# Rotary cross-attention: moments of x ahead of the first rotation, key-block buffer cleared and first filled during the projections

### What does this kernel compute?

```python
x = x + _L0_xattn_ref(_layernorm(x), ctx_1024, pos, pos, Wq, Wkv, Wout, bout)

def _L0_xattn_ref(x, ctx, pos_map, ctx_pos_map, Wq, Wkv, Wout, bout):   # 32 heads of 8
    q = (x @ Wq).reshape(b, n, 32, 8)
    k, v = split(ctx @ Wkv, 2)
    q, k = apply_axial_rope(q, pos_map), apply_axial_rope(k, ctx_pos_map)
    w = softmax(einsum('bqhd,bkhd->bhqk', q, k) / sqrt(8))
    return einsum('bhqk,bkhd->bqhd', w, v).reshape(b, n, 256) @ Wout + bout
```

### What was edited?

In the projections' part VectorE takes the moments of all of x before it rotates the first keys; the scaling of x stays behind that rotation. Its waits for the weights and for the rotation factors move or go. `nmax` and `kz` are allocated for both parts. GpSimd clears both in the projections' part, once x is scaled; the sync engine, once `kz` is clear and four fills of `kT` are out, loads the first five groups of key blocks there. The attention's part loads from the sixth group on. Its TensorE waits no more for the clearings, its VectorE for that of `nmax` only.

```diff
@@ -41,6 +41,7 @@
 A_STACK = P // A_GROUP
 A_BASE = 10000.0
 A_KSLOTS = 5
+A_NSLOTS = 3
 
 B_HEADS, B_KV, B_HD, B_BASE = 32, 8, 64, 150000.0
 B_PAIRS = B_HEADS // 2
@@ -297,6 +298,9 @@
 
         a.qT, a.kT = (a.sb("a_" + n, [P, A_GROUPS, TOK], F32R) for n in ("qT", "kT"))
         a.v = a.sb("a_v", [P, TILES, DIM])
+        a.nmax = a.sb("a_nmax", [P, A_NSLOTS, TPB, P], F32R)
+        a.kz = a.sb("a_kz", [P, A_KSLOTS, A_GROUP, SEQ], F32R)
+        a.s_nzero, a.s_kzero = a.sem("a_nzero"), a.sem("a_kzero")
         rope_projections(nc, m, a)
         rope_attention(nc, m, a)
 
@@ -431,9 +435,6 @@
 
             @block.vector
             def _(dve):
-                dve.wait_ge(m.s_a_weights, 64)
-                dve.wait_ge(m.s_rot, 1)
-
                 def rotate(b, n):
 
                     for i in range(TPB):
@@ -450,10 +451,12 @@
                         dve.wait_ge(s_rest, 2 * (b - 1) + n + 1)
                     dve.tensor_tensor(rotated[:, n, :], mul[:, n, 0, :], mul[:, n, 1, :], ALU.add).then_inc(s_r, 1)
 
+                dve.wait_ge(m.s_x, 16)
+                layernorm_variance(dve, ln, lambda i: m.x[:, i, :], 0)
+                dve.wait_ge(m.s_rot, 1)
                 dve.wait_ge(s_kv_ps, 1)
                 rotate(0, 0)
-                dve.wait_ge(m.s_x, 16)
-                vector_layernorm(dve, ln, lambda i: m.x[:, i, :], lambda i: h[:, i, :], 0)
+                layernorm_result(dve, ln, lambda i: m.x[:, i, :], lambda i: h[:, i, :], 0)
                 dve.wait_ge(s_q_ps, 1)
                 rotate(0, 1)
                 for b in range(1, BATCH):
@@ -462,17 +465,37 @@
                     dve.wait_ge(s_q_ps, b + 1)
                     rotate(b, 1)
 
+            @block.sync
+            def _(sp):
+                sp.wait_ge(a.s_kzero, 1)
+                sp.wait_ge(s_rT, FILLS)
+                for n in range(A_KSLOTS):
+                    load_key_blocks(sp, m, a, n)
+
             @block.gpsimd
             def _(pool):
                 pool.memset(stacked[:, :, :, BLOCKS - 1, :].rearrange("p n o e -> p (n o) e").bitcast(F32), 0.0).then_inc(s_zero, 1)
                 pool.wait_ge(s_zero, 1)
                 pool.memset(stacked[:, 0, :, BLOCKS - 1, 0:1].bitcast(F32), 1.0).then_inc(s_zero, 1)
                 gpsimd_rstd(pool, ln, m, 0)
+                pool.wait_ge(ln.done, TILES)
+                pool.memset(a.kz[:].bitcast(F32), 0.0).then_inc(a.s_kzero, 1)
+                pool.memset(a.nmax[:].bitcast(F32), 0.0).then_inc(a.s_nzero, 1)
                 for b in range(BATCH):
                     for n in range(2):
                         pool.wait_ge(s_rounded, 2 * b + n + 1)
                         pool.tensor_tensor(stacked[:, n, :, REST[n], :], rotated[:, n, :].rearrange("p (o e) -> p o e", e=A_HD),
                                            stacked[:, n, :, 0, :].bitcast(F32), ALU.subtract).then_inc(s_rest, 1)
+
+
+def load_key_blocks(sp, m, a, n):
+
+
+    b, g = divmod(n, A_GROUPS)
+    for c in range(A_GROUP):
+        at = slice(c * A_STACK, (c + 1) * A_STACK)
+        sp.dma_start(a.kz[at, n % A_KSLOTS, c, :].bitcast(F32), a.kT[at, g, b * SEQ:(b + 1) * SEQ].bitcast(F32))\
+            .then_inc(m.s_a_kz[n % A_KSLOTS], 16)
 
 
 def rope_attention(nc, m, a):
@@ -484,13 +507,12 @@
     AT_TURN, AT_SCORE, AT_VALUES = 6, 9, 15
     STEPS = HEADS + AT_VALUES + 16
     WIDE = TPB * SEQ
-    PSLOTS, QSLOTS, NSLOTS, KSLOTS = 8, 3, 3, A_KSLOTS
+    PSLOTS, QSLOTS, NSLOTS, KSLOTS = 8, 3, A_NSLOTS, A_KSLOTS
     MAXROW = 3 * A_HD
     with ExitStack() as stack:
         t = Memory(nc, stack)
-        nmax = t.sb("a_nmax", [P, NSLOTS, TPB, P], F32R)
+        nmax, kz = a.nmax, a.kz
         qm = t.sb("a_qm", [P, QSLOTS, SEQ], F32R)
-        kz = t.sb("a_kz", [P, KSLOTS, A_GROUP, SEQ], F32R)
         s_kz = m.s_a_kz
         vaug = t.sb("a_vaug", [P, 2, TPB, A_HEADS, A_STACK])
         prob = t.sb("a_prob", [P, PSLOTS, WIDE])
@@ -517,18 +539,12 @@
             b, r = divmod(s - lag - (HEADS // BATCH - A_GROUP + AT_VALUES), A_HEADS)
             return b if r == 0 and 0 <= b < BATCH else None
 
-        s_kzero = t.sem("a_kzero")
         with nc.Block() as block:
             @block.sync
             def _(sp):
-                sp.wait_ge(s_kzero, 1)
-                for n in range(GROUPS):
-                    b, g = divmod(n, A_GROUPS)
-                    if n >= KSLOTS:
-                        sp.wait_ge(s_score, A_GROUP * (n - KSLOTS + 1))
-                    for c in range(A_GROUP):
-                        at = slice(c * A_STACK, (c + 1) * A_STACK)
-                        sp.dma_start(kz[at, n % KSLOTS, c, :].bitcast(F32), a.kT[at, g, b * SEQ:(b + 1) * SEQ].bitcast(F32)).then_inc(s_kz[n % KSLOTS], 16)
+                for n in range(KSLOTS, GROUPS):
+                    sp.wait_ge(s_score, A_GROUP * (n - KSLOTS + 1))
+                    load_key_blocks(sp, m, a, n)
 
             @block.tensor
             def _(pe):
@@ -623,7 +639,6 @@
                     mm.then_inc(s_y, 1)
                     free.append((s_x, b + 1))
 
-                pe.wait_ge(s_zero, 3)
                 for s in range(STEPS):
                     u, h = s, s - AT_SCORE
                     scores(u if u < HEADS else None, h if 0 <= h < HEADS else None)
@@ -641,7 +656,7 @@
 
             @block.vector
             def _(dve):
-                dve.wait_ge(s_zero, 3)
+                dve.wait_ge(a.s_nzero, 1)
 
                 def normalise(b, i):
 
@@ -707,15 +722,13 @@
 
             @block.gpsimd
             def _(pool):
-                pool.memset(nmax[:].bitcast(F32), 0.0).then_inc(s_zero, 1)
                 pool.memset(vaug[:], 0.0).then_inc(s_zero, 1)
-                pool.memset(kz[:].bitcast(F32), 0.0).then_inc(s_kzero, 1)
-                pool.wait_ge(s_zero, 2)
+                pool.wait_ge(s_zero, 1)
                 for j in range(2):
                     ones = vaug[:, :, :, :, :].rearrange("p s t (g j c) e -> p (s t g) j c e", j=2, c=A_GROUP)
                     last = pool.memset(ones[:, :, j, :, j * 2 * A_HD + A_HD], 1.0)
                 last.then_inc(s_zero, 1)
-                pool.wait_ge(s_zero, 3)
+                pool.wait_ge(s_zero, 2)
                 for b in range(BATCH):
                     if b >= 2:
                         pool.wait_ge(s_pv, (b - 1) * A_GROUPS)
```

### What did one profiled run look like?

How to read it: one execution, slowest core, us unless ns; L and a number is a source line. 1 busy time by engine, 2 the same in 40 slices (tenths; PEclk the granted TensorE clock), 3 DMA queues, 4 the chain that set the end, 5 groups by cost and what they waited for, 6 DMA issues and landing times. The chain is left out here.

```text
span 1429.2 us, 22649 instructions
## 1 busy us (share of the span) xinstructions
PE 1277.6 (89%) x8184; PEld 1022.5 (72%) x8184; DVE 714.3 (50%) x1562; ACT 659.1 (46%) x1667; POOL 522.0 (37%) x499
## 2 busy tenths in 40 slices
PE   4679993689999999968999999988999997999997
PEld 3556661457766667647888888877989986778885
DVE  4356655454655645436333333385555555733335
ACT  2646661245545545543344343355555552343432
POOL 1320003344434434323455555313222231355544
PEclk8979996999999999997999999999999997999999
DMA  6011101000000000014111111000000001243422
GB/s 225 1 38 33 32 20 45 1 1 2 1 1 1 2 1 1 2 55 138 45 44 44 44 46 42 1 20 1 1 1 2 1 1 56 81 122 104 120 83 89
DMA packets 43326, 55.21 MB, mean 39 GB/s; under 512 B 6592, under 2 KB 36032, under 8 KB 42976
## 3 DMA queue, kind: packets, MB, share of 16 engines
q1 hardware_dynamic: 43232, 53.97, 12.6%
HBM read 48.58 MB, written 1.18 MB: 35 GB/s over the span
## 5 line engine op out<-in xcount | busy, mean ns | idle before, releaser
L103 PE MATMUL ps<-c_hT,c_w_parts 128*128 128x512 f32 x768 | 182.5, 394 | 0.6 <-DVEq L1366 0.6
L103 PEld LDWEIGHTS ps<-c_hT,c_w_parts 128*128 128x128 f32 x768 | 144.0, 190 | 29.4 <-issue 0.7
L103 PE MATMUL ps<-e_hT,e_up 128*128 128x512 f32 x576 | 140.8, 397 | 0.1
L1774 POOL TENSOR_TENSOR d_prob<-d_prob,d_inv 128x512 f32<-128x512 f32 x64 | 66.7, 1042 | 174.4 <-DVE d_inv L1736 174.1
L1422 POOL TENSOR_TENSOR c_act<-c_hidden,c_act 128x512 fp32r<-128x512 f32 x64 | 81.6, 1297 | 132.1 <-ACT c_act L1323 132.1
L103 PEld LDWEIGHTS ps<-e_hT,e_up 128*128 128x128 f32 x576 | 109.7, 191 | 25.2 <-DVE e_hidden L2013 0.6
L1160 POOL TENSOR_TENSOR b_prob<-b_prob,b_inv 128x256 f32<-128x256 f32 (+1 forms) x128 | 103.2, 827 | 58.3 <-DVE b_inv L1037 58.3
L672 DVE TENSOR_REDUCE a_nmax<-ps 128x2 fp32r<-128x512 f32 x128 | 81.9, 686 | 59.7 <-PE ps L558 59.4
L1107 ACT ACTIVATE b_prob<-ps,b_nmax 128x128 f32<-128x128 f32 (+1 forms) x256 | 105.3, 423 | 12.5 <-DVE b_nmax L1042 11.5
L1096 ACT ACTIVATE b_probT<-ps 128x512 f32<-128x512 f32 x64 | 38.2, 598 | 156.3 <-PE ps L918 156.3
L1660 ACT ACTIVATE d_prob<-ps,d_nmax 128x256 f32<-128x256 f32 x128 | 59.6, 471 | 95.8 <-DVE d_nmax L1732 95.8
(11 more groups left out here) (322 smaller groups left out, 2901.6 us busy)
## 6 DMA issues: line engine op xcount, KB each, us to landing
c_w<-in_L_ffn_w SPq DMA_DIRECT2D x48, 256.0 KB, 3.2
e_raw<-in_e_blocks SPq DMA_DIRECT2D x24, 384.0 KB, 3.3
e_spread<-e_weights SPq DMA_DIRECT2D x16, 384.0 KB, 4.3
a_kz<-a_kT SPq DMA_DIRECT2D x128, 32.0 KB, 1.8
e_spread<-e_weights SPq DMA_DIRECT2D x16, 256.0 KB, 4.2
wq<-in_L_ffn_wq SPq DMA_DIRECT2D x1, 2048.0 KB, 11.9
wo<-in_L_ffn_wo SPq DMA_DIRECT2D x1, 2048.0 KB, 17.3
wq<-in_L_xattn_Wq SPq DMA_DIRECT2D x1, 2048.0 KB, 11.3
```

The costliest lines, as they stand in the source:

```text
L103: mm = pe.matmul(out, lhsT[a], rhs[b], start=start and n == 0, stop=stop and n == len(terms) - 1)
L1774: pool.tensor_tensor(p, p, inv[:, u, :].unsqueeze(2).to_broadcast([P, GQ, SEQ]), ALU.mult).then_inc(s_prob, 1)
```

### How long did it take before?

| what | before |
|---|---|
| median of 3 runs | 1437.51 us (1431.13 to 1439.19) |
| the profiled execution | 1430.94 us, span 1429.2 us |
| PE busy in the span | 1277.6 us (89%) |
| PE busy, 68 to 80 us | 0.0 us |
| load of x | issued at 2.29 us, lands 6.9 us later |
| first instruction of GpSimd in the projections' part | 11.11 us |
| first and last ScalarE evacuations of `kT`, `qT` in it | 36.83 us, 66.10 us |
| first instruction in the attention's part | 67.61 us, clearing `nmax` (0.74 us) |
| clearing of `vaug` | 68.28 us, 3.51 us |
| 128 key-block loads | 0.51 to 1.51 us to issue, 1.8 us to landing |

### Did it help?

| what | before | after |
|---|---|---|
| median, first comparison | 1435.8 us (4 runs, 1431.13 to 1439.19) | 1412.01 us (4 runs, 1410.46 to 1413.83) |
| the profiled execution | 1430.94 us, span 1429.2 us | 1413.83 us, span 1412.0 us |
| PE busy in the span | 1277.6 us (89%) | 1280.4 us (91%) |

The account below looks back on a forecast made before the run. Two waits of the first stage, before the transposes and at the attention's start, were taken to delay everything behind them; 5.4 + 0.5 + 12.4 + 2 = about 20 us, from a median of 1437.5 and a profiled 1430.9, gave 1416 us, range 1408 to 1424.

Parts of the forecast that it names:

- Moments in VectorE's idle time, 5.4 us gone: Before the first transposes: moments of x fit VectorE's idle time, so scaling follows the first rotation at once, 5.4 us gone.
- Some 0.5 us for the scaling without GpSimd's subtraction inside it: Scaling of x in the projections: its eight instructions may lose some 0.5 us, as GpSimd's subtraction no longer overlaps them.
- The clearings ahead of GpSimd's subtraction cost nothing: Projections: GpSimd's 5.1 us of clearing before its subtraction ends near 26, while TensorE is still busy; nothing charged.
- 12.4 us at the block change: Start of the attention: TensorE's 13.48 us wait for key blocks shrinks to about 1.1 us, 12.4 us gone.
- Perhaps 2 us more, by clock and loads: Start of the attention: without the low-clock stretch (0.52) and the further 1.2 us wait for loads, perhaps 2 us more.
- The later stages keep their order, and with it the lead: Stages after the first: they keep their order; the sum of about 20 us was carried to the end without loss.
- The strongest way to the other side: First stage: moments cost 3.6 us, clearing 5.1, value buffer some 5; 6 of 20 us left, 1439 us; within 0.5% 0.05.

### Why was the prediction right, and where it was not?

Main cause of the outcome: two waits of the first stage went, and neither came back. TensorE no longer waits for VectorE to take moments and GpSimd to take a power between the first rotation and the scaling of x (its first transposes moved from 26.88 to 20.67 us), and the attention no longer waits for a buffer to be cleared and loaded (TensorE's idle time there fell from 13.48 to 1.10 us). With the moments moved alone the kernel took 0.9945 of the time before, with the buffer moved alone 0.9884; multiplied they give 0.983, and the whole change measured 0.984.

- *Moments in VectorE's idle time, 5.4 us gone.* Right. Moved alone, they brought the transposes 4.8 us forward in a trace whose projections began 0.7 us late, so 5.5 us.
- *Some 0.5 us for the scaling without GpSimd's subtraction inside it.* Right in kind, but sized at about half: the eight scalings took 3.60 us before and 2.67 after, 0.93 us. With the moments alone the subtraction ran inside the scalings again, and they took 3.63 us: one of them took 1.37 us and the median one 0.41. With the buffer moved alone they took 2.67 us, so these 0.9 us come from the clearings, which push the subtraction back, and not from the moments. The Trainium skill, page "SBUF — State Buffer", section "Who interferes with whom", says that a VectorE instruction in a two-port mode and a GpSimd instruction exclude each other, and that the second to issue is blocked, not slowed. The rows agree in that one scaling alone was held up, by 0.96 us; in which mode it ran they do not show.
- *The clearings ahead of GpSimd's subtraction cost nothing.* Right. With the whole change the subtraction ended at 26.96 us, and TensorE took its blocks at 27.44, directly behind the queries. With the buffer moved alone, the projections ended at the same time as before to 0.03 us.
- *12.4 us at the block change.* Right: 18.94 us of lead at the first row maximum less 6.56 at the last evacuations are 12.38. With the clearing early and the loads late TensorE waited 4.85 us there instead of 1.10: of the 12.4 us the loads are 3.8, the clearings 8.6.
- *Perhaps 2 us more, by clock and loads.* It was 2.5 us (lead 18.94 to 21.47), most of it from the clock: with TensorE kept busy through the old wait, and the loads still late, the way from the cleared buffer to the first product with values shrank by 2.0 us. With the buffer cleared early but loaded late the clock was at 0.50 again, and the way from the first row maximum to that product took 10.96 us, against 9.14 in the changed kernel.
- *The later stages keep their order, and with it the lead.* The order was kept, the lead in the trace not: of 21.5 us at the first product with values, 20.6 were left at the start of the second stage, and 16.2 at its first row maxima. This is the step that failed in part: the prediction carried the whole gain through at no loss, and left out the clock. At the tail of the attention VectorE waited 5.45 us for TensorE's last products, where it had waited 4.50 us before. The granted clock fell to 0.50 (1.2 GHz) at the thin end of the attention and came back to 1.00 (2.4 GHz) near 239 us, while in a second trace of the same kernel it came back near 225 us, and the loss was gone (43.2 us from the start of the stage to its first row maxima, against 47.7, and 43.3 before). The same four key products took 3.75 us in the one trace and 1.96 in the other. By the end the two were 0.5 us apart all the same (spans of 1412.0 and 1411.5 us, 17.2 and 17.7 under the kernel before). The second lost 3.1 us again at the start of the first mixture: from its first moments to the choice of experts it took 20.9 us there against 17.8, with the clock at 0.50 from 620 to 640 us against 0.59 and then 0.67. The Trainium skill, page "TensorE: Matmul & The Clock Gate", part 1, says that the gate's window runs freely, so that one kernel shows different numbers of slow matmuls from run to run; these two traces of one kernel agree, with 4.5 us between them in this stretch.
- *The strongest way to the other side* needed a first rotation held by the moments and an attention held by the value buffer. Neither came: the first rotation started at 15.76 instead of 15.64 us, and the first product with values waited for a softmax, not for the buffer.

The median of 1412.0 us lies in the forecast range of 1408 to 1424, 4 us under the predicted 1416. That it is not further off is in part luck: the predicted gain was 4 us too small by the first comparison, and the starting point was unsure by more, a median of 1437.5 and a profiled run of 1430.9 us. The sum of the terms was 20 us, the trace shows 21.5 at the first product with values, and the medians differ by 23.8 and 20.9 us in two comparisons, with intervals of 19 to 28 us and of 15 to 31 us. The spans of the traces give 17 to 18 us. What is open is where exactly between these the gain lies: single spans of one kernel spread by 12 to 16 us along with the mean granted clock, and holding the clock up at one more place (36 extra products at the start of the second stage) did not move the median (1411.7 us).

### What carries over to other kernels?

Buffers that must be cleared before their first use, and small chains over data that has long arrived, belong in the idle time of the engine that does them, one part earlier: look for who waits at the start of a part, follow the wait to its first cause, and ask when its inputs were really ready. When clearing is moved ahead of a helper's work on the critical chain, check in the rows that this work still ends before its taker is free; here 0.5 us were left. For an effect of under 1 % compare events of the traces one after the other, since a single span carries the luck of the clock.

### What did the runs show of the hardware that was not expected?

- The mean granted clock of one kernel varied from 0.947 to 0.959 over 13 runs, and the span with it from 1439.5 to 1423.9 us.
- Extra products did not keep the clock for what follows at the start of the second stage: it rose to 1.00 while they ran and from 220 us on it was at 0.51 again, 6 us after their end. Behind them had come 3.5 us of idle time and four transposes. In front of the attention, with row maxima directly behind 54 extra products, it stayed at 1.00.
- A part that starts with the clock at 1.00 instead of 0.50 gained 2.0 us in its first 14 us, although it also waits for loads and for VectorE.
- The granted clock rose without work on TensorE: in one trace of the changed kernel it was 0.50 from 200 to 204 us and 0.84 on average from 205 to 210 us, where TensorE ran nothing, and 0.50 again from 210 to 225 us. In the other trace it stayed at 0.50 throughout.
